# Experts' ups with the tokens stationary and 352 weight columns moving, the gated rows turned by way of DRAM

## The edit

In the ups the turned tokens become the stationary side, one tile of 128 at a time, and the weights move, 352 columns in each matmul; gate and up come out with the tokens on the partitions. The gated rows (128 tokens x 352, padded to 384) therefore have to be turned before the downs. SyncE stores them to DRAM in four pieces of 32 partitions, in which the 32 x 32 blocks change places, and loads them back a step later; VectorE turns the blocks three steps after the product, and then they are split. TensorE alternates one up tile of an expert with one down tile of the expert before. The rows of the down weights are loaded in pieces of 32, in the order that the turned rows have. The tokens' buffer becomes single, the up weights' buffer double. In the last expert, the last two tiles are turned by TensorE instead, without DRAM. SyncE's loop over the experts is unrolled, and the order of the output rows' gathers and scatters on GpSimd is adapted.

```diff
+    a_rows = nc.dram_tensor("a_rows", (E * CT, P, AW), F32).ap()
...
+            def store_gated(e, t):
+
+                u = e * CT + t
+                sp.wait_ge(s_mul3, u + 1)
+                after(sp, s_ast, 64 * u)
+                spread = a_rows[u].rearrange("(q i) (x d) -> x i q d", q=4, x=4)
+                for x in range(4):
+                    sp.dma_start(spread[x], gated3[32 * x:32 * x + 32, t % 3].rearrange("i (q d) -> i q d", q=4)
+                                 ).then_inc(s_ast, 16)
+
+            def load_gated(e, t):
+
+                u = e * CT + t
+                sp.wait_ge(s_ast, 64 * (u + 1))
+                after(sp, s_ain, 16 * u)
+                after(sp, s_t4, u - CT + 1)
+                sp.dma_start(a_in[:, t], a_rows[u]).then_inc(s_ain, 16)
...
+            for e in range(E):
+                for t in range(CT if e < E - 1 else 3):
+                    store_gated(e, t)
+                    if t == 0 and e > 0:
+                        if e + 1 < E:
+                            load_expert_up(e + 1, 1)
+                        load_expert_down(e, 1)
...
+                    if e or t:
+                        load_gated(*stepped(e, t, 1))
...
+            def silu_gated(e, t):
+                u = e * CT + t
+                after(act, s_g3, u + 1)
+                after(act, s_ast, 64 * (u - 1))
+                act.activation(gated3[:, t % 3, 0:I], ps[:, 0, 0:I], ACT.Silu).then_inc(s_sl3, 1)
+
+            def hi_a(e, t):
+                after(act, s_t4, e * CT + t + 1)
+                after(act, s_u3, e * CT + t + 2)
+                copy_hi(a_turned(t, HI), turned_a(), s_ah3)
...
+            def times_up(e, t):
+                u = e * CT + t
+                after(dve, s_sl3, u + 1)
+                after(dve, s_u3, u + 1)
+                dve.tensor_tensor(gated3[:, t % 3, 0:I], gated3[:, t % 3, 0:I], ps[:, 1, 0:I], ALU.mult).then_inc(s_mul3, 1)
...
+            def turn_a(e, t):
+                u = e * CT + t
+                after(dve, s_ain, 16 * (u + 1))
+                after(dve, s_al3, u)
+                dve.transpose(ps[:, 7, 0:AW], a_in[:, t]).then_inc(s_t4, 1)
+
+            def lo_a(e, t):
+                after(dve, s_ah3, e * CT + t + 1)
+                copy_lo(a_turned(t, LO), turned_a(), a_turned(t, HI), s_al3)
...
-            def up_unit(e, u):
-                h, c = u // NC, u % NC
-                v, m, t0, t1 = e * 6 + u, CH[c], HALF[h][0], HALF[h][1]
-                n = (t1 - t0) * P
-                after(pe, s_tl3, e * CT + t1)
+            def up_tile(e, t):
+                u = e * CT + t
+                after(pe, s_tl3, u + 1)
+                if t == 0:
+                    after(pe, s_ul, (NJ + (e + 1) * NC) * 2)
                 for g, read, signal in ((0, s_sl3, s_g3), (1, s_mul3, s_u3)):
-                    after(pe, s_ul, (NJ + e * NC + c) * 2 + g + 1)
-                    after(pe, read, v)
+                    after(pe, read, u + (read is s_mul3 and isinstance(e, int) and (e, t) == (E - 1, CT - 1)))
                     i = 0
-                    for w, a in PASSES:
+                    for a, w in PASSES:
                         for k in range(KD):
-                            mm = pe.matmul(ps[0:m, g, 0:n], up_w[:, c, g, w, k, 0:m],
-                                           g_t[:, e % 2, a, k, t0 * P:t1 * P],
+                            low = (e % 2) * UP_STEP + (g * 2 + w) * KD * I + k * I
+                            mm = pe.matmul(ps[:, g, 0:I], g_t[:, a, k, t * P:(t + 1) * P], area_a[:, bass.ds(low, I)],
                                            start=(i == 0), stop=(i == 3 * KD - 1))
                             i += 1
                     mm.then_inc(signal, 1)
...
+            def turn_gated(t):
+
+                pe.wait_ge(s_mul3, (E - 1) * CT + 3 + 2 * (t - 2))
+                if t == 4:
+                    pe.wait_ge(s_al3, SLOTS - 1)
+                for c in range(NC):
+                    mm = pe.transpose(ps[:, 6, c * P:(c + 1) * P], gated3[:, 2, c * P:(c + 1) * P], ident[:, :])
+                mm.then_inc(s_t5, 1)
...
+            for t in range(CT):
+                up_tile(0, t)
+            for t in range(CT):
+                up_tile(1, t)
+                down_tile(0, t)
+            with pe.Fori(2, E - 1) as e:
+                for t in range(CT):
+                    up_tile(e, t)
+                    down_tile(e - 1, t)
+            last = E - 1
+            up_tile(last, 0)
+            down_tile(last - 1, 0)
+            down_tile(last - 1, 1)
+            up_tile(last, 1)
...
+            up_tile(last, 3)
+            down_tile(last, 0)
+            turn_gated(3)
+            up_tile(last, 4)
+            down_tile(last, 1)
+            turn_gated(4)
+            down_tile(last, 2)
+            down_tile(last, 3)
+            down_tile(last, 4)
```

More of the change, by code:

```diff
@@ L77, in routed_block_program @@
     N = BT * P
-    HALF = [(0, 2), (2, CT)]
+    AW = 3 * P
     SLOTS = E * CT
@@ L146, in routed_block_program @@
         ahead_u = rows[:, CT * W:CT * W + 2 * KD * CH[2]].rearrange("p (g k m) -> p g k m", g=2, k=KD)
-        ahead_d = rows[:, 8 * W:8 * W + D]
+        low = CT * W + 2 * KD * CH[2]
+        gated3 = rows[:, low:low + 3 * AW].rearrange("p (s n) -> p s n", s=3)
+        a_in = acc[:, 5:5 + CT, 0:AW]
         def x_in(k):
@@ L172, in h2_turned, with g_bank, turned_g, g_turned @@
             return h2_t[:, u // BT, part, :, u % BT * P:(u % BT + 1) * P].rearrange("p k (j i) -> p k j i", j=4)
[L174 to L179, removed]
+        def g_bank(e, t):
+            return 6 + t % 2 if isinstance(e, int) and e == 0 else 6
+        def turned_g(e, t):
+            return ps[:, g_bank(e, t), :].rearrange("p (j k i) -> p k j i", j=4, k=KD)
+        def g_turned(t, part):
+            return g_t[:, part, :, t * P:(t + 1) * P].rearrange("p k (j i) -> p k j i", j=4)
+        def turned_a():
+            return ps[:, 7, 0:AW].rearrange("p (x c i) -> p c x i", x=4, c=NC)
+        def a_turned(t, part):
+            return a3_t[:, t, :, part, :].rearrange("p c (x i) -> p c x i", x=4)
+        def up_part(e, g, part):
+            low = (e % 2) * UP_STEP + (g * 2 + part) * KD * I
+            return area_a[:, bass.ds(low, KD * I)].rearrange("p (k m) -> p k m", k=KD)
         def home(b):
@@ L204, in is_first, with expert_up_raw, expert_down_raw, ups_landed @@
             return isinstance(j, int) and (j, b) == (0, 0)
-        def expert_raw(e, c):
+        def expert_up_raw(e, c):
             if isinstance(e, int) and (e, c) == (0, NC - 1):
-                return ahead_u, ahead_d[0:CH[c]]
-            q = NJ + e * NC + c
-            return raw_u[:, q % 2, :, :, 0:CH[c]], raw_d[0:CH[c], q % 2]
+                return ahead_u
+            return raw_u[:, (NJ + e * NC + c) % 2, :, :, 0:CH[c]]
+        def expert_down_raw(e, c):
+            return raw_d[0:CH[c], (NJ + e * NC + c) % 2]
+        def ups_landed(e, c):
+            return 32 * (e * NC + c + 1)
+        def downs_landed(e, c):
+            return 16 * (e * (I // 32) + min(4 * (c + 1), I // 32))
+        def stepped(e, t, back):
+            return (e, t - back) if t >= back else (e - 1, t - back + CT)
         ident = sb("ident", [P, P])
@@ L347, in load_shared, with load_expert_up @@
                 sp.dma_start(raw_d[:, q % 2], sh_dn.rearrange("(j p) d -> j p d", p=P)[q]).then_inc(s_raw, 16)
-            def load_expert(e, c):
+            def load_expert_up(e, c):
                 q = NJ + e * NC + c
[L352 to L355, removed]
-                else:
-                    hold(s_ul, (q - 1) * 2)
-                    hold(s_dl, q - 1)
+                after(sp, s_wu, ups_landed(e, c) - 32)
+                if (e, c) == (0, NC - 1):
+                    sp.wait_ge(s_tt, NT)
+                else:
+                    sp.wait_ge(s_ul, (q - 1) * 2)
@@ L359, in load_expert, with load_expert_down @@
                 for g in range(2):
-                    sp.dma_start(up[:, g],
+                    sp.dma_start(expert_up_raw(e, c)[:, g],
                                  w_ug.rearrange("e (k p) m -> e p k m", p=P)[e, :, :, g * I + c * P:g * I + c * P + CH[c]]
-                                 ).then_inc(s_raw, 16)
-                sp.dma_start(down, w_dn[e, c * P:c * P + CH[c], :]).then_inc(s_raw, 16)
+                                 ).then_inc(s_wu, 16)
+            def load_expert_down(e, c):
+                q = NJ + e * NC + c
+                after(sp, s_wd, downs_landed(e, c - 1) if c else downs_landed(e - 1, NC - 1))
+                sp.wait_ge(s_dl, q - 1)
+                for k in range(CH[c] // 32):
+                    low = k * NC * 32 + c * 32
+                    sp.dma_start(raw_d[32 * k:32 * k + 32, q % 2], w_dn[e, low:low + 32, :]).then_inc(s_wd, 16)
@@ L433, in _ @@
             load_shared(NJ - 1)
+            sp.wait_ge(s_raw, 48 * NJ)
             for c in range(NC):
[L435 to L438, removed]
```

(209 more changed lines are left out.)

79 lines of the change are left out of this document (40 added, 39 removed).

## The computation

```python
gate_up = jnp.einsum('ecd,edm->ecm', buf, w_up_gate)        # (8, 640, 512) x (8, 512, 704)
gate, up = jnp.split(gate_up, [I], axis=-1)                  # I = 352
h = jax.nn.silu(gate) * up
out_buf = jnp.einsum('eci,eid->ecd', h, w_down)              # (8, 640, 352) x (8, 352, 512)
gathered = out_buf[e_flat, jnp.minimum(safe_pos, C - 1)]
...
y = jnp.zeros((T, d), x_flat.dtype).at[tok].add(w[:, None] * gathered)
```

## Where the time went without the edit

| | before |
|---|---|
| median of 3 runs | 774.36 us (774.12 to 776.56) |
| profiled execution: its time, its span | 777.04 us, 775.3 us |
| TensorE matmul busy | 763.6 us (98%), 3875 instructions |
| VectorE busy | 511.3 us (66%), 930 instructions |
| ScalarE busy | 228.3 us (29%) |
| GpSimd busy | 266.2 us (34%) |
| chain that ended last | TensorE 97%, of it the expert ups (L1535) 22% and downs (L1548) 10% |
| DMA | 107.20 MB, mean 138 GB/s |

### Profiler output for the unedited kernel

How to read it: one execution, slowest core, us unless ns; L and a number is a source line. 1 busy time by engine, 2 the same in 40 slices (tenths; PEclk the granted TensorE clock), 3 DMA queues, 4 the chain that set the end, 5 groups by cost and what they waited for, 6 DMA issues and landing times.

```text
span 775.3 us, 12752 instructions
## 1 busy us (share of the span) xinstructions
PE 763.6 (98%) x3875; PEld 654.6 (84%) x3876; DVE 511.3 (66%) x930; ACT 228.3 (29%) x423; POOL 266.2 (34%) x344
## 2 busy tenths in 40 slices
PE   6999999999999999999999999999999999999997
PEld 6788888886888888888888888889999999999996
DVE  5888899984446776745545545787666666757632
ACT  2422333332122311212212122334343433433411
POOL 4665543300071000243433000176355353453432
PEclk9999999999999999999999999999999999999999
DMA  6235652770010101199998110256765755756422
GB/s 234 80 130 182 178 150 89 220 208 18 24 38 12 41 0 42 44 252 243 250 266 225 41 35 5 91 204 221 231 193 168 218 171 162 218 161 207 130 71 79
DMA packets 99185, 107.20 MB, mean 138 GB/s; under 512 B 20462, under 2 KB 76782, under 8 KB 99152
## 3 DMA queue, kind: packets, MB, share of 16 engines
q0 software_dynamic: 18896, 57.72, 23.7%
q1 hardware_dynamic: 80256, 49.07, 22.5%
HBM read 75.16 MB, written 35.28 MB: 142 GB/s over the span
## 4 chain that ended last, share of the span: by engine, by line
PE 97%; DVE 1%; DMA 1%; POOL 0%; issue 0%; ACT 0%; SPq 0%; POOLq 0%; ACTq 0%
PE ps L1422 31%; PE ps L1535 22%; PE ps L1453 15%; PE ps L1350 13%; PE ps L1548 10%; PE ps L1338 2%; PE ps L1464 1%; PE ps L1319 1%; DMA acc<-in_ctx 1%; DVE area_a L844 1%; PE ps L1480 0%; PE ps L1329 0%; POOL out_x L594 0%; PE ps L1473 0%; DVE rows L918 0%
## 5 line engine op out<-in xcount | busy, mean ns | idle before, releaser
L1422 PE MATMUL ps<-area_b,area_a 128*128 128x512 f32 x1032 | 241.5, 390 | 0.0
L1422 PEld LDWEIGHTS ps<-area_b,area_a 128*128 128x128 f32 x1032 | 193.4, 188 | 40.6 <-issue 0.3
L1535 PE MATMUL ps<-area_a 128*128 (+5 forms) x1152 | 173.7, 308 | 0.0
L1535 PEld LDWEIGHTS ps<-area_a 128*128 128x128 f32 (+1 forms) x1152 | 168.2, 180 | 5.5
L1453 PE MATMUL ps<-area_a 128*128 128x512 f32 x528 | 127.0, 389 | 0.0
L1453 PEld LDWEIGHTS ps<-area_a 128*128 128x128 f32 x528 | 99.0, 188 | 21.0 <-DVE area_a L844 0.4
L1350 PE MATMUL ps<-area_a,area_b 128*128 x456 | 115.2, 401 | 0.6 <-DVE area_b L844 0.5
L1049 DVE TENSOR_TENSOR acc<-acc,ps 128x512 f32<-128x512 f32 x176 | 115.0, 682 | 0.0
L1081 DVE TENSOR_TENSOR gated<-gated,ps 128x512 f32<-128x512 f32 x44 | 30.2, 687 | 119.5 <-PE ps L1422 119.4
L1350 PEld LDWEIGHTS ps<-area_a,area_b 128*128 128x128 f32 x456 | 82.6, 188 | 18.4 <-issue 1.9
L570 POOL DMA_INDIRECT rows<-xh_rows,pos x40 | 42.3, 1058 | 134.4 <-DVE ve L1192 86.0
(11 more groups left out here) (167 smaller groups left out, 700.6 us busy)
## 6 DMA issues: line engine op xcount, KB each, us to landing
g_rows<-rows SPq DMA_DIRECT2D x160, 64.0 KB
rows<-g_rows POOLq DMA_DIRECT2D x40, 256.0 KB, 5.1
raw_u<-in_L_ffn_w_up_gate SPq DMA_DIRECT2D x32, 256.0 KB, 3.8
raw_u<-n_L_ffn_shared_w_up_gate SPq DMA_DIRECT2D x22, 256.0 KB, 3.4
acc<-in_ctx SPq DMA_DIRECT2D x4, 1024.0 KB, 9.5
acc<-xh_rows SPq DMA_DIRECT2D x4, 1024.0 KB, 6.2
raw_d<-in_L_ffn_w_down SPq DMA_DIRECT2D x16, 256.0 KB, 4.2
acc<-xh_rows SPq DMA_DIRECT2D x12, 256.0 KB, 4.5
```

The source lines that it names most:

```text
L1422: mm = pe.matmul(ps[:, g, :], weights[:, g, w, k, :], h2_t[:, b, m, k, :], start=(i == 0), stop=(i == 3 * KD - 1))
L1535: mm = pe.matmul(ps[0:m, g, 0:n], up_w[:, c, g, w, k, 0:m], g_t[:, e % 2, a, k, t0 * P:t1 * P], start=(i == 0), stop=(i == 3 * KD - 1))
```

## Forecast, written ahead of the run

The prediction took TensorE to bound the kernel in the experts. From 774.4 us it took 14 us for shorter ups and added 1 us for the last expert, giving 761 us, between 757 and 773.

## On the chip

Faster: a run takes 0.74% less time than it did.

| | before | after |
|---|---|---|
| median of 6 runs | 774.32 us (773.49 to 776.56) | 769.41 us (765.85 to 771.71) |
| ratio, 95% interval | | 0.9926 (0.9909 to 0.9942) |
| profiled execution: its time, its span | 777.04 us, 775.3 us | 768.91 us, 767.1 us |
| first expert matmul to TensorE's last | 251.6 us | 242.9 us |
| TensorE's last matmul to the end | 4.2 us | 8.0 us |

By the ratio the change is worth 5.7 us (4.5 to 7.0); 13.3 were forecast. The execution profiled before came to its first expert matmul 3.4 us later than the one after (519.57 against 516.17 us). So the traces are compared from that matmul on: 255.7 us before and 250.9 after, 4.8 us less.

What follows compares the result with a forecast made beforehand.

Steps and rivals of the forecast that it cites:

- Faster, because TensorE bounds the experts and gets fewer columns: Experts: TensorE's groups follow without a gap, 31.43 us per expert, so fewer up columns shorten the kernel; chance of faster 0.8.
- Ups 1.8 us shorter per expert, 14 us in all: Up matmuls on TensorE: 19.3 us per expert instead of 21.1, 1.8 us less, 14 us over eight experts.
- The round trip lies off the path as long as it stays within three steps: Gated rows through DRAM: no cost to the path if inside three steps of 5.9 us.
- VectorE has room for the turns: VectorE in the experts: busy 21.88 of 32.4 us, it gains five turns of about 0.6 us and has room.
- DMA engines near full, 90%, but still inside: DMA engines per expert: 3200 more packets, 6.7 us, make 26.5 of 29.6 us; loads land later but still inside.
- The strongest rival: DMA in the experts: short packets cost twice, 33.2 us per expert, TensorE waits, about 788 us; chance of slower 0.14.
- About 1 us for the last expert: Last expert: six added turns on TensorE and some waiting add about 1 us, by estimate.

## Looking back

### Why the direction was right and the size was wrong

**Main cause.** The change makes TensorE's work in the experts 17.5 us shorter (251.6 us before, 234.1 at the pace after) and gives 12.6 of them back. In pauses and slowed matmuls go 8.8 us: with the gated rows' round trip through DRAM, TensorE took 242.9 us from the first expert matmul to its last, and without it 236.4, so 6.5 us are the round trip's, and 2.3 stay without it. At the end go 3.8 us, where output rows are scattered later than before. With the round trip left out and the last scatters let go one by one, the kernel took 0.9793 (0.977 to 0.9816) of the time before, 16.1 us less; with the change as it is, 0.9926 (0.9909 to 0.9942), 5.7 us less; these differ by 10.4 us, and 6.5 + 3.8 are 10.3. The measured 769.4 us lies inside the forecast range of 757 to 773 us, but the sum had nothing for the round trip; that the matmuls gave 3.8 us more than forecast hid part of it by luck.

**Faster, because TensorE bounds the experts and gets fewer columns: right.** In the trace before its groups follow each other without a gap, 31.4 us per expert. The ups of an expert moved 46080 columns in 144 matmuls (three chunks, 24 matmuls each with 256 and with 384); now they move 42240 in 120.

**Ups 1.8 us shorter per expert, 14 us in all: right in kind, a little small.** The pace after is 29.2 us per expert, 2.23 less, which is 17.8 us over eight; the six turns on TensorE in the last expert take 0.5 of it. The up tile with 352 columns moving took 3.80 us for 24 matmuls, 158 ns each, where a line between 256 columns (120 ns) and 384 (175 ns) had given 161. The Trainium skill, page "TensorE: Matmul & The Clock Gate", section "Wait — 56ns, not 53.3ns?", puts back-to-back matmuls, once warm, N / 2.4 GHz + about 2.5 ns apart, which for 352 columns makes 149 ns, an estimate. The trace, where each matmul has a weight load of its own, shows 9 ns more; whether the weight loads make the difference no run here shows.

**The round trip lies off the path as long as it stays within three steps: this step failed.** The prediction put the round trip at nothing; it cost TensorE 6.5 us. The steps were long enough for the rows themselves: VectorE waited 6.1 us in all for returned rows, in the last expert, and TensorE had no pause there. What was left out is who else stands in the queue. SyncE issues stores, loads and the weight loads of the next experts in order, and waits in between: 26.3 us for products, 24.0 us ahead of a store until the one before has landed. ScalarE, which had waited 1.4 us for weights in the experts before, waited 33.9 us after, and not at all with the round trip left out; VectorE and then TensorE stand behind it.

How much of this lateness is the wait's and how much the traffic's stays open. One of the two later pauses (0.69 us) comes through SyncE's queue, by a store that landed late and a weight load behind it; the other (0.88 us) through GpSimd's, where the load of tokens stands behind gathers. With the wait for the store before taken away and all traffic kept, the later pauses were absent (TensorE busy 188.55 of 189 us instead of 187.35), but the ratio, 0.9903 (0.9877 to 0.9929), overlaps that of the change. A kernel that kept the wait and the traffic, with two weight loads issued ahead of the first stores, had no later pauses either (180 of 180 us busy).

**VectorE has room for the turns: right.** A turn took 0.58 us, and VectorE was busy 140 of 189 us in the middle experts.

**DMA engines near full, 90%, but still inside: about right.** The share was 0.84 in the middle experts, and with two weight loads issued ahead a share of 0.88 was borne there without a pause. With a quarter of the round trip's packets it was 0.69, and ScalarE's waits for weights between 553 and 735 us fell from 26.4 to 10.7 us; taking away the wait for the store before left 17.6. By these traces the traffic does make the weights later, though the engines are not over-full. The strongest rival, that the short packets would cost twice, did not come: 33.8 ns per hardware packet after, 33 before, and the packets that the kernel with a quarter of them leaves out had taken 35 ns each (from 548 to 735 us, 44059 packets in 49.5% of 16 engines against 29088 in 32.0%). The Trainium skill, page "DMA: Bandwidth & Descriptors", section "Specifications", has 512 bytes as the smallest transfer at full rate. With 384-byte pieces this trace's mean time per packet hardly rose; a shorter packet in the same time is a lower rate, so the trace does not speak against that.

**The start, which the prediction did not price.** Ahead of expert 0's last tile and of expert 1's first stand pauses of 1.26 and 2.38 us, and the tile behind them ran 1.5 us longer at a mean granted clock of 0.72: some 5.5 us with the gaps around them. A quarter of the traffic left both pauses and the slow tile (1.04 and 2.38 us), and taking away the wait for the store before left both pauses (1.43 and 2.39 us), without the slow tile. Issuing two weight loads ahead of the first stores shortened one and opened a new one of 4.07 us behind the next load: the ratio was 0.9974. With no round trip at all one pause of 1.48 us was left, without the slow tile. So at the start most of the loss is the round trip's place in the queue: the loads stand behind stores that wait for their products. Which order would serve both stays open.

**About 1 us for the last expert: mis-sized.** With the six turns (0.5 us) the end took about 4.3. TensorE's last matmul was followed by 8.0 us where it had been 4.2: as the downs run one expert behind, all five tiles of the last expert are scattered at the end, and only after all five gathers. With a wait for each tile's own gather the stretch was 4.2 to 4.3 us, in all three kernels that had it.

What also stays open is why the pauses vary from execution to execution; the six times of the change spread over 5.9 us, and one profiled execution of a kernel with the same round trip had 10.8 us of idle time where another had 5.2.

### What to carry to other kernels

A detour that is off the critical path in its own steps still costs what it does to its neighbours in an in-order queue: before adding transfers, list what stands behind them there, and give every wait in that queue its price. A semaphore for each slot took the waits for landed stores, 24.0 us, out of the queue here without any change in traffic, but the queue then waited for products instead, 52.9 us where it had been 26.3; that this made the kernel faster the times do not show (0.9903 against 0.9926, with overlapping intervals). A pause that one profiled execution shows and another does not is no proof for the edit between them. And when a stage is moved one step later, look at the end of the kernel: what used to be spread over the last stage piles up behind the last matmul.

### What the runs showed of the hardware

A pause of 2.4 us in TensorE was followed by a tile at a lower granted clock in some executions (5.29 us instead of 3.80, clock 0.72, in the change) and by one of nearly normal length in others (a pause of 2.39 us, then 3.95 us, clock 1.00, in the kernel without the wait for the store before). So such a pause can cost half as much again as its length, but not each time.
